# Index copies moved from GpSimd to ScalarE in four edge passes, and another norm in the first

### What is the reference?

```python
edge_index = jnp.stack([src, dst])
x = _layernorm(x + _L0_gnn_ref(x, W, b, edge_index))              # segment max of messages
x = _layernorm(x + _L1_gnn_ref(x, edge_index, edge_attr_16, ...)) # attention, self loops
x = _layernorm(x + _L2_gnn_ref(x, edge_index, ...))               # gated sum, two-layer prompt
x = _layernorm(x + _L3_gnn_ref(x, edge_index, edge_attr_64, ...)) # message, mean, update, norm
def _layernorm(x, axis=-1, eps=1e-05):
    m = jnp.mean(x, axis=axis, keepdims=True)
    v = jnp.var(x, axis=axis, keepdims=True)
    return (x - m) / jnp.sqrt(v + eps)
```

### What was edited?

ScalarE copies the indices that GpSimd's transfers of the next step need, at the start of its own step, into four small tiles in turn instead of two; GpSimd no longer copies (but for the first three steps) and has no wait for copies. In the first edge pass the power on GpSimd is replaced by a square root on ScalarE, a reciprocal and one Newton step on VectorE, and the norm is applied on ScalarE instead of VectorE.

```diff
-        index_now = [sb(f"index_now{i}", [P, 2 * K], I32) for i in range(2)]
-        put_now = [sb(f"put_now{i}", [P, K], I32) for i in range(2)]
+        index_now = [sb(f"index_now{i}", [P, 2 * K], I32) for i in range(4)]
+        put_now = [sb(f"put_now{i}", [P, K], I32) for i in range(4)]
...
         def pool_program(...):
...
-            def await_copies():
-                if copies[0]:
-                    pool.wait_ge(indexed, copies[0] + copies[1])
-                    pool.sem_inc(pool_checked, 1)
...
             def body(t, u):
                 await_step(pool, t * ALL, step_done)
-                await_copies()
+                pool.sem_inc(pool_checked, 1)
                 if norms:
                     ln_power(pool, norms * K, u).then_inc(powered, 1)
                 start_gathers(t, u)
...
                 gathered.wait(pool, (u - 1) % 2)
                 scattered.wait(pool, (u - 1) % 2)
                 pool.sem_inc(pool_checked, 1)
-                copy_indexes(t + 1, u + 1)
                 if norms:
                     pool.wait_ge(powered, t + 1)
                 pool.sem_inc(step_done, 1)
...
+        def copy_next_indexes(act, t, u, groups, gathered_by=(), put=None, put_lag=0):
+            if not isinstance(t, int) or t + 3 < groups:
+                for n, index in enumerate(gathered_by):
+                    act.activation(index_now[(u + 1) % 4][:, n * K:(n + 1) * K], index[:, bass.ds((t + 3) * K, K)], ACT.Copy)
+            if put is not None and (not isinstance(t, int) or 0 <= t + 1 - put_lag < groups):
+                act.activation(put_now[(u + 1) % 4][:], put(t + 1 - put_lag), ACT.Copy)
...
 pass_l0, GpSimd: pool_program(...)
-                                 (7, d1, tables[0]), STEPS, *RANGE, 1,
-                                 put=lambda b: put_first[:, bass.ds((GROUPS - 1 - b) * K, K)])
+                                 (7, d1, tables[0]), STEPS, *RANGE)
 pass_l0, ScalarE:
                     def body(t, u, on):
-                        await_step(act, t, step_done)
+                        due = t * ALL
+                        await_step(act, due, step_done)
+                        act.sem_inc(act_waited, 1)
+                        copy_next_indexes(act, t, u, GROUPS, put=put_from_end, put_lag=7)
+                        if on(6):
+                            for k in range(K):
+                                act.activation(tiles(d1[(u - 6) % 4])[k], tiles(yn[(u - 6) % 4])[k], ACT.Identity,
+                                               bias=shift_c[(u - 1) % 2][:, k:k + 1],
+                                               scale=rstd[(u - 1) % 2][:, k:k + 1])
                         if on(0):
...
                             act.activation(xst[u % 2], b_xs[:], ACT.Copy)
...
                             act.activation(xdt[u % 2], b_xd[:], ACT.Copy)
+                        act.wait_ge(var_ready, due + ALL)
+                        act.activation(root[:, 0:K], var[0][:, 0:K], ACT.Sqrt).then_inc(root_ready, ALL)
                         if on(1):
...
 pass_l0, VectorE:
                         await_step(dve, t, step_done)
+                        dve.scalar_tensor_tensor(gap2[:, 0:K], gap[:, 0:K], 0.25, gap[:, 0:K], ALU.mult, ALU.mult)
+                        dve.drain()
+                        dve.scalar_tensor_tensor(var[0][:, 0:K], spread[:, 0:K], 1.0 / D, gap2[:, 0:K], ALU.mult,
+                                                 ALU.add).then_inc(var_ready, ALL)
...
                             ln_stats(dve, yn[(u - 4) % 4], 0)
-                        dve.drain()
+                        dve.wait_ge(root_ready, t + ALL)
+                        dve.reciprocal(inverse_root[:, 0:K], root[:, 0:K])
+                        dve.drain()
+                        dve.tensor_tensor(product[:, 0:K], var[0][:, 0:K], inverse_root[:, 0:K], ALU.mult)
+                        dve.scalar_tensor_tensor(early[:], mean2[(u - 1) % 2][:, 0:K], -0.5, inverse_root[:, 0:K],
+                                                 ALU.mult, ALU.mult)
                         if on(2):
                             dve.tensor_tensor(yt[u % 2], run[(u - 2) % 4], own[(u - 1) % 2], ALU.add)
-                        ln_shift(dve, K, u)
-                        if on(6):
-                            ln_apply(dve, d1[(u - 6) % 4], yn[(u - 6) % 4], 0, u)
+                        ln_means(dve, K, u)
                         if on(7):
...
-                        ln_variance(dve, K, u).then_inc(step_done, 1)
+                        dve.drain()
+                        dve.scalar_tensor_tensor(factor[:, 0:K], product[:, 0:K], -0.5, inverse_root[:, 0:K],
+                                                 ALU.mult, ALU.mult)
+                        dve.drain()
+                        dve.scalar_tensor_tensor(rstd[u % 2][:, 0:K], factor[:, 0:K], 1.5, inverse_root[:, 0:K],
+                                                 ALU.add, ALU.mult)
+                        dve.scalar_tensor_tensor(shift_c[u % 2][:], factor[:, 0:K], 1.5, early[:], ALU.add,
+                                                 ALU.mult).then_inc(step_done, 1)
...
 ScalarE, pass_l1_logits, pass_l1_sums and pass_l3, first in the step:
+                        copy_next_indexes(act, t, u, GROUPS, (src_index,))
+                        copy_next_indexes(act, t, u, GROUPS, put=put_at_last, put_lag=6)
+                        copy_next_indexes(act, t, u, GROUPS, (src_index,), put_at_last, 14)
```

More of the change, by code:

```diff
@@ L647, in pool_program @@
         def pool_program(pool, step_done, name, groups, gathers, scatter, steps, first_full, end_full, norms=0,
-                         put=None, add_index=None):
+                         add_index=None):
             indexed = sem(f"{name}_index_copied")
@@ L655, in pool_program, with copy_first_indexes @@
             scattered = Tally(pair(f"{name}_scattered") if scatter else (), K if scatter else 0)
-            per_step = len(gathers) + (put is not None)
             at_lag, from_ring, to_table = scatter or (None, None, None)
[L658 to L670, removed]
-            def await_copies():
-                if copies[0]:
-                    pool.wait_ge(indexed, copies[0] + copies[1])
-                    pool.sem_inc(pool_checked, 1)
+            first_copies = [0]
+            def copy_first_indexes(t, u):
+                for n, (ring, table, index) in enumerate(gathers):
+                    pool.tensor_copy(index_now[u % 4][:, n * K:(n + 1) * K],
+                                     index[:, bass.ds((t + 2) * K, K)]).then_inc(indexed, 1)
+                    first_copies[0] += 1
             def start_gathers(t, u):
@@ L685, in start_gathers @@
                             out=ring[(u + 2) % 4][:, k * P:(k + 1) * P], out_offset=None, in_=table,
-                            in_offset=bass.IndirectOffsetOnAxis(ap=index_now[u % 2][:, at:at + 1],
+                            in_offset=bass.IndirectOffsetOnAxis(ap=index_now[u % 4][:, at:at + 1],
                                                                 axis=0)).then_inc(gathered.add(u % 2), 16)
@@ L699, in body @@
                                 out=to_table,
-                                out_offset=bass.IndirectOffsetOnAxis(ap=put_now[u % 2][:, k:k + 1], axis=0),
+                                out_offset=bass.IndirectOffsetOnAxis(ap=put_now[u % 4][:, k:k + 1], axis=0),
                                 in_=from_ring[(u - at_lag) % 4][:, k * P:(k + 1) * P], in_offset=None,
@@ L719, in body @@
                 pool.sem_inc(step_done, 1)
-            copy_indexes(-2, -2)
-            copy_indexes(-1, -1)
-            await_copies()
+            for t in (-2, -1, 0):
+                copy_first_indexes(t, t)
+            if first_copies[0]:
+                pool.wait_ge(indexed, first_copies[0])
+                pool.sem_inc(pool_checked, 1)
             start_gathers(-2, -2)
@@ L726, in pool_program @@
             gathered.wait(pool, 0)
-            copy_indexes(0, 0)
             pool.sem_inc(step_done, 1)
@@ L733, in pool_program @@
                 scattered.enter(i, first_full)
-                copies[1] = (i - first_full) * per_step
                 for u in range(UNROLL):
@@ L739, in pool_program @@
             scattered.leave(trips)
-            copies[0] += (trips - 1) * UNROLL * per_step
-            copies[1] = 0
             for t in range(end_full, steps):
@@ L1272, in pass_l0 @@
                 sem(f"l0_{n}") for n in ("src_turned", "dst_turned", "self_done", "sum_turned", "state_turned"))
+            var_ready, root_ready = sem("l0_var"), sem("l0_root")
+            shift_c = [sb(f"l0_shift{i}", [P, K]) for i in range(2)]
+            early = sb("l0_early_shift", [P, K])
             STEPS = GROUPS + 8
@@ L1292, in _, with put_from_end @@
                     act.sem_inc(step_done, 1)
+                    def put_from_end(b):
+                        return put_first[:, bass.ds((GROUPS - 1 - b) * K, K)]
                     def body(t, u, on):
```

(53 more changed lines are left out.)

### What does the profiler show before the change?

One profiled execution on the slowest core, in us unless ns is written; L12 is line 12 of the kernel. 1 busy time (PEld: TensorE's weight loads), 2 busy tenths in 40 slices (PEclk: granted clock), 3 DMA queues, 4 the chain that ended last, 5 costly groups with the idle time before them and its releaser, 6 DMA issues. The chain is left out here.

```text
span 4333.1 us, 79842 instructions
## 1 busy us (share of the span) xinstructions
PE 3153.8 (73%) x17271; PEld 2171.0 (50%) x17271; DVE 3257.4 (75%) x13837; ACT 2581.3 (60%) x6287; POOL 2946.2 (68%) x3350
## 2 busy tenths in 40 slices
PE   3777777666376556648878588888888886788883
PEld 2777777444222124326666455555555554444442
DVE  6999999677433377757666389999989998587777
ACT  2999999433144324432222178888888887555553
POOL 3555555387777427755666578888888887577775
PEclk9999999888699879878888799999999998899986
DMA  4888887688477568844555355665555553554441
GB/s 147 295 292 290 292 293 277 226 271 262 157 250 244 167 198 257 255 147 104 106 105 100 63 185 196 198 200 200 198 190 200 198 196 131 171 146 139 139 131 41
DMA packets 577619, 829.25 MB, mean 191 GB/s; under 512 B 97371, under 2 KB 300425, under 8 KB 577494
## 3 DMA queue, kind: packets, MB, share of 16 engines
q1 hardware_dynamic: 499094, 716.87, 50.0%
q0 software_dynamic: 78400, 111.04, 10.5%
HBM read 445.33 MB, written 386.98 MB: 192 GB/s over the span
## 5 line engine op out<-in xcount | busy, mean ns | idle before, releaser
L580 PE MATMUL bank<-ident,arena 128*128 128x128 f32 (+1 forms) x4508 | 703.8, 301 | 817.4 <-POOLq L719 282.7
L580 PEld LDWEIGHTS bank<-ident,arena 128*128 128x128 f32 (+1 forms) x4508 | 538.0, 151 | 1103.3 <-POOLq L719 302.2
L684 POOL DMA_INDIRECT arena<-state,index_now x392 | 415.0, 1059 | 195.6 <-issue 108.1
L876 ACT ACTIVATE arena<-arena,na_shift,na_rstd 128x128 f32<-128x128 f32 x1274 | 510.2, 480 | 22.5 <-POOLq L854 12.0
L698 POOL DMA_INDIRECT state<-arena,put_now x392 | 408.2, 1041 | 151.5 <-issue 100.9
L1167 DVE BATCH_NORM_STATS2 bank<-arena 128x6 f32<-128x128 f32 x2352 | 501.7, 281 | 0.0
L849 POOL DMA_INDIRECT arena<-in_x_dram,index_now x392 | 372.4, 950 | 174.7 <-issue 94.7
L707 POOL DMA_INDIRECT readout<-arena,add_now x196 | 317.3, 1619 | 217.2 <-issue 102.5
L1140 ACT ACTIVATE arena<-arena,shift,rstd 128x128 f32<-128x128 f32 x784 | 321.3, 485 | 0.0
L915 DVE BATCH_NORM_STATS2 na_stats<-arena 128x6 f32<-128x128 f32 x1568 | 320.7, 277 | 0.0
L1056 POOL TENSOR_TENSOR arena<-arena,n_beta 128x512 f32<-128x512 f32 x196 | 250.1, 1276 | 83.3 <-DVE rstd L1216 68.1
(11 more groups left out here) (317 smaller groups left out, 8267.6 us busy)
## 6 DMA issues: line engine op xcount, KB each, us to landing
state<-arena SPq DMA_DIRECT2D x196, 512.0 KB
readout<-zeros SPq DMA_DIRECT2D x198, 256.0 KB, 5.2
arena<-in_x_dram SPq DMA_DIRECT2D x98, 512.0 KB, 4.9
arena<-readout SPq DMA_DIRECT2D x196, 256.0 KB
arena<-state SPq DMA_DIRECT2D x196, 256.0 KB
state<-arena SPq DMA_DIRECT2D x196, 256.0 KB, 3.0
out_dram<-arena SPq DMA_DIRECT2D x196, 256.0 KB, 3.0
arena<-goes_on SPq DMA_DIRECT2D x147, 256.0 KB, 3.8
```

Of the source, the lines that this page charges most:

```text
L580: last = pe.transpose(to[0:width, k * P:(k + 1) * P], of[:, k * width:(k + 1) * width], ident[:])
L684: pool.indirect_dma_start(out=ring[(u + 2) % 4][:, k * P:(k + 1) * P], out_offset=None, in_=table, in_offset=bass.IndirectOffsetOnAxis(ap= ...
L876: return act.activation(tiles_of(to)[k], tiles_of(of)[k], ACT.Identity, bias=shifts[(u - 1) % 2][:, c:c + 1], scale=n_rstd[(u - 1) % 2][:, ...
```

### How fast was the old version?

| what | value |
|---|---|
| median of three runs | 4331.44 us |
| profiled execution, its own time and its span | 4334.87 us, 4333.1 us |
| busy: TensorE, VectorE, ScalarE, GpSimd | 73%, 75%, 60%, 68% |
| mean granted TensorE clock | 0.912 of full |
| GpSimd index copies L669 / L665 (count, median) | 147, 0.21 to 0.22 us / 98, 0.20 us |
| GpSimd power L532, first edge pass (count, median) | 57, 1.05 us |
| gather step of the logits pass, from the first transfer at 1300.52 us to the next step's at 1306.66 | 6.14 us |
| sums pass, 1600 to 1880 us: GpSimd idle at L698 after the index copy L669 | 30.7 us in 35 waits |
| last pass, 3760 to 4160 us: GpSimd idle at L684 after the index copy L669 | 23.3 us in 27 waits |
| last pass, the same stretch: VectorE idle at L2009 until GpSimd's step signal L719 | 70.8 us in 26 waits |

### What was predicted before the run?

GpSimd was taken to set the step in all four passes. Gains of 40 + 38 + 33 + 15 = 126 us, less 6 us for steps another wait sets, bring 4331 us to 4211 us, range 4145 to 4285.

### Faster or slower?

The kernel now needs 3.8% less time.

The kernel takes 4169.01 us (median of four runs, 4162.90 to 4169.88) against 4331.76 (4326.73 to 4333.17) before: a ratio of 0.9623, 95% interval 0.9607 to 0.9640, 163 us faster. The profiled execution took 4162.9 us with a span of 4161.1 us.

A forecast was written before the change was run, and what follows sets the result against it.

The forecast's parts named there:

- The main cause: All four passes: GpSimd sets the step, copying four indices (0.19 us) and standing 0.81 us until the first gather.
- The logits pass, 40 us expected: Logits gather pass: 47 steps fall from 6.14 to about 5.1 us, taken as 0.85 us each, 40 us.
- held back to 0.85 us a step: Logits pass: a fifth more speed brings DMA, at 0.76 share, near saturation, so 0.85 us a step is taken.
- The sums pass, 38 us expected: Sums pass: steps of about 7.0 us (40 steps, 280 us) fall to about 6.2 us, 38 us.
- The floor of 5.7 us a step: Sums pass: at a DMA share of 0.81, DMA alone needs 5.7 us a step.
- The last pass, 33 us expected: Last pass: some 33 steps that gather and scatter, at about 11.4 us, lose about 1 us each, 33 us.
- the steps at both ends: Last pass, steps that do not both gather and scatter: other engines set the pace, so no gain counted.
- The first edge pass, 15 us expected: First edge pass: GpSimd loses copy, power and gaps (1.3 us), but the step gains only 0.3 us, 15 us.
- The step was put at 6.0 us: First edge pass: VectorE waits for ScalarE's root some 3.3 us in, ending near 6.0 us against 6.4 now.
- The way to a slower kernel: Edge passes: DMA saturated, three gain nothing; root 0.5 us later a step in the first; about 4350 us, slower 0.04.

### Why was the prediction right in the cause and off in its terms?

The forecast was 4211 us, a gain of 120; it was 4169 us, a gain of 163. The main cause is the one it named. GpSimd copied the indices for its next transfers at the turn of each step and waited for its own copy: in the logits pass it stood idle for 0.81 us after a copy of 0.19 us, where 0.30 us lies between any two transfers, and the other four engines waited for GpSimd. What shows it: with all copies left on GpSimd but made a step earlier, so that the wait was long satisfied, the kernel took 4188.4 us, against 4297.1 us with the wait on fresh copies; both had the new norm. That is 109 of the 163 us. The new norm alone gave 33 us (4329.8 to 4297.1), and taking the copies off GpSimd altogether the remaining 20 or so.

**The logits pass, 40 us expected: 39.2 measured.** The size was right, in part by luck, since two steps to it were wrong. The forecast let a step fall from 6.14 us to 5.1, the price of four short transfers; but in the 6.14 us one transfer had taken 1.37 us, and the turn alone is worth 1.00 - 0.30 = 0.70 us, which is 33 us in 47 steps. Then it held back to 0.85 us a step because transfers would near saturation. With a third of the pass's bytes taken away (the zeroing of a table, done elsewhere) the DMA share fell from 0.86 to 0.62, and the pass took 263.4 us against 262.2, so there was no saturation to hold back for. GpSimd's own time between the marks, before and after, is 201 and 189 us of transfers, 9 and 0 of copies and 91 and 73 idle: 12 of the 39.2 us are transfers that took less time, which was not forecast. What does hold the mean step at 262.2 / 48 = 5.5 us, above four transfers at 1.25 us, is that some transfers still occupy GpSimd for 1.4 to 1.9 us instead of 0.94 (1.43 at 1242.08 us, 1.79 at 1132.36 us), so that the mean of all is 1.04. Why was not tested, but a lead is at the end.

**The sums pass, 38 us expected: 35.9 between the marks and 5.9 behind them.** The floor of 5.7 us a step worked out from the DMA share did not bind: a step took 6.1 us, and with the zeroing taken out of this pass too it took 287.3 us against 291.5, which is within the spread of such figures. The turn was dearer here than in the logits pass: 43 copies took 35.9 us before the change, up to 1.24 us each, and 42 of them ended within 0.15 us of the end of a long VectorE operation, as in these rows of the kernel before:

```profile
1644.07 1.28 DVE L1711 TENSOR_TENSOR_SCAN arena<-arena 128x512 f32<-128x512 f32 x1
1644.08 1.23 POOL L669 COPY put_now<-put_at_last 128x4 int32 x1
...
1646.19 0.99 POOL L698 DMA_INDIRECT state<-arena,put_now  x1 [0.88 <-POOL put_now L669]
```

The median turn had been 1.79 us, and yet a step lost only 35.9 / 48 = 0.75 us: transfers took 199 us instead of 187, and VectorE took over some steps. After the change 21 of 40 steps still begin on GpSimd's signal and 10 on VectorE's last operation.

**The last pass, 33 us expected: 39.2 and 3.5 us.** A step with gathers and scatters was expected to lose 1 us, and it did, about: over 31 such steps the mean fell from 12.23 to 11.28 us, which is 29 us (the forecast had read 11.4 us for the step before). The other 10 us between the marks came in the steps at both ends, which the forecast put at nothing because other engines would set their pace.

**The first edge pass, 15 us expected: 52, of which 39.5 between the marks and 12.6 behind them.** This is the term that was mis-sized most. The stretches listed in the result sum to 175.8 us against 126 us forecast, and 37 of these 50 us are in this pass. Two things failed in it.

- The step was put at 6.0 us, set by VectorE behind ScalarE's root, from a root 3.3 us into the step. The mechanism is right, and VectorE does set the step and does wait for the root (0.78 us in the step at 905.6 us). But the root came after 2.9 us and the step took 5.69 us: ScalarE's evictions overlap, with starts 0.48 us apart for 0.57 us each. And the 6.4 us of before was an average that held the short steps at the ends; most full steps had been 6.5 us and some 7. So a full step lost 0.83 us, not 0.3 (which is itself less than 6.4 - 6.0), and the pass 39.5 us between its marks.
- The last steps were left out. After the last product the pass still has seven steps that only scatter, and GpSimd is their limit with or without the norm's work. Before, each was 6.5 us; after, four transfers at 1.29 us make 5.2 us, which is 9 us in seven steps. The stretch to the next pass fell from 77.5 to 64.9 us.

These rows show it, first of the kernel before, then of the one after, timelines of GpSimd in the last steps of the first pass:

```profile
1112.38 1.06 POOL L698 DMA_INDIRECT state<-arena,put_now  x1 [0.30 <-issue]
1113.42 0.23 POOL L669 COPY put_now<-put_at_first 128x4 int32<-128x4 int32 x1
1113.82 1.05 POOL L532 TENSOR_TENSOR rstd<-var,half_neg 128x4 f32<-128x4 f32 x1 [0.17 <-issue]
1115.06 1.05 POOL L698 DMA_INDIRECT state<-arena,put_now  x1 [0.20 <-issue]
```

```profile
1079.24 0.98 POOL L687 DMA_INDIRECT state<-arena,put_now  x1 [0.30 <-issue]
1080.52 0.98 POOL L687 DMA_INDIRECT state<-arena,put_now  x1 [0.30 <-issue]
1081.81 0.98 POOL L687 DMA_INDIRECT state<-arena,put_now  x1 [0.30 <-SPq L637]
```

The way to a slower kernel, a saturated DMA and a late root, did not come about. The DMA went to a share of 0.94 and 313 GB/s in the first pass without stretching it. The late root is real but small: with the index copies back on GpSimd, made a step ahead, the first pass took 254.1 us against 265.9, so of what the norm's new path gained, the copy in front of it gave back about 12 us.

### What carries over to other kernels?

A copy of 0.2 us can make a gap of 1.0 us, 0.7 us more than without it, where the engine waits for it in the same step and an indirect transfer comes next; issue such an operation one step earlier, on whichever engine, before paying to move it. Choose the engine pass by pass: an operation of 0.2 us is free on an engine with idle time and costs at least its length on the chain that sets the step, as ScalarE's copy did in the first pass (0.32 us a step). In a software pipeline count the steps at the ends separately, since there another engine may be the limit, and do not take a DMA share above 0.8 for a floor without removing some bytes to see. Price a gap against the gap that will be left, and look at the spread of an operation's durations in each pass, not at its median over all.

### What did the hardware show that was not expected?

- An operation that waits for GpSimd's copy starts much later when it is an indirect transfer than when it is a small tensor operation: 0.81 to 0.89 us after the copy against 0.17 to 0.18 us for the power. With a wait only for a copy that is a step old, the transfer follows a copy after 0.16 us.
- The 16 DMA engines were busy to 0.94 and moved 313 GB/s over 230 us in the first pass, and removing a seventh of the bytes did not shorten the pass (264.8 against 265.9 us).
- Indirect transfers of 128 rows of 512 bytes occupy GpSimd for 0.94 to 0.98 us with 0.30 us between two, but some of them for up to 1.9 us: in the logits pass 47 of 182 took more than 1.3 us before the change and 28 of 181 after it.
- Long spans on GpSimd go with VectorE's work. In the logits pass before, all 62 transfers over 1.15 us ran beside a VectorE operation, and of the 120 shorter ones 62 ran beside none; in the sums pass 42 of 43 index copies, which take 0.2 us in the logits pass, took longer and ended with a VectorE operation. No run isolates it, so that VectorE holds them up is argued and not shown.
